# The last three steps of a recommendation tower reordered on three engines, the last tile in pieces

## What was changed

Four things are done. In steps 14, 15 and 16 the tile before the last (`NT - 2`) goes its way in another order: its `flat_linear(.., 4)` and `stats` come one step later than before, its `normalise` and `z_transposes` move to step 15, ScalarE and not VectorE applies gain and bias (`znt_two`), two of its four `top1` groups move behind the last `gram`, and `add_dense` comes behind the loop. The last tile is normalised, transposed and scaled in three pieces of 128 columns, each with a semaphore count of its own and a PSUM bank of its own, and its `top1` goes by input pieces `c` and not by output groups `o`. `top1_dense` and two `top2` steps stand ahead of the transposes of the last tile, two others behind them. The last `top2` writes two banks, so that ScalarE and VectorE each do one half of the last ReLU. Apart from that, the tiles 0 and 1 have their `shuffle` and `z_transposes` ahead of the `transposes` of unit `i+2` in the steps with `k == 2`.

```diff
@@ -219,6 +219,7 @@
         h1_done, h1_ready, h2_done, h2_ready, y_done, y_ready = (
             sem(n) for n in ("h1_done", "h1_ready", "h2_done", "h2_ready", "y_done", "y_ready"))
         stored = sem("stored")
+        znt_part, h2_half = sem("znt_part"), sem("h2_half")
 
         def kof(u):
 
@@ -230,6 +231,16 @@
             if t == NT - 1:
                 return (pq[:, 0:P], pw[0][:, 0:P], pw[1][:, 0:P], pv[:, 0, 0:P])[o]
             return ph[:, o * P:(o + 1) * P]
+
+        def h2_sums(t, o):
+
+            if t == NT - 1:
+                return (ph[:, 0:P], po[:, 0:P])[o]
+            return ph[:, o * P:(o + 1) * P]
+
+        def zt_last(c):
+
+            return (pg[:, 0:P], pv[:, 1, 0:P], po[:, 0:P])[c]
 
         def d_bank(o):
 
@@ -447,7 +458,10 @@
                     mm = pe.transpose(po[:, c * P:(c + 1) * P], zn[:, c * P:(c + 1) * P], pa("ident"))
                 mm.then_inc(znt_done, 1)
 
-
+            def z_transpose_last(c):
+
+                pe.wait_ge(zn_ready, NT + c)
+                pe.transpose(zt_last(c), zn[:, c * P:(c + 1) * P], pa("ident")).then_inc(znt_done, 1)
 
             def top1_dense():
                 t = NT - 1
@@ -463,12 +477,25 @@
                     pe.wait_ge(znt_ready, t + 1)
                     if t == 0:
                         pe.wait_ge(ld_w1, 16 * KD)
-                    elif t < NT - 1:
+                    else:
                         pe.wait_ge(y_ready, t)
                 for c in range(KD):
                     mm = pe.matmul(h1_sums(t, o), w1s[:, c, o * P:(o + 1) * P], znt[:, c, :],
-                                   start=(c == 0 and t < NT - 1), stop=(c == KD - 1), skip_group_check=True)
+                                   start=(c == 0), stop=(c == KD - 1), skip_group_check=True)
                 mm.then_inc(h1_done, 1)
+
+            def top1_last(c):
+
+                t = NT - 1
+                if c < KD - 1:
+                    pe.wait_ge(znt_part, c + 1)
+                else:
+                    pe.wait_ge(znt_ready, t + 1)
+                for o in range(KH):
+                    mm = pe.matmul(h1_sums(t, o), w1s[:, c, o * P:(o + 1) * P], znt[:, c, :],
+                                   start=False, stop=(c == KD - 1), skip_group_check=True)
+                    if c == KD - 1:
+                        mm.then_inc(h1_done, 1)
 
             def top2(t, c):
 
@@ -478,14 +505,17 @@
                 if t == NT - 1 and c == 0:
                     pe.wait_ge(y_ready, t)
                 for o in range(H2 // P):
-                    mm = pe.matmul(ph[:, o * P:(o + 1) * P], w2s[:, c, o * P:(o + 1) * P], h1[:, c, :],
-                                   start=(c == 0 and o == 0), stop=(c == KH - 1), skip_group_check=True)
-                if c == KH - 1:
-                    mm.then_inc(h2_done, 1)
+                    mm = pe.matmul(h2_sums(t, o), w2s[:, c, o * P:(o + 1) * P], h1[:, c, :],
+                                   start=(c == 0 and (o == 0 or t == NT - 1)), stop=(c == KH - 1),
+                                   skip_group_check=True)
+                    if c == KH - 1 and (t == NT - 1 or o == H2 // P - 1):
+                        mm.then_inc(h2_done, 1)
 
             def top3(t):
                 pe.wait_ge(h2_ready, t + 1)
                 for c in range(H2 // P):
+                    if t == NT - 1 and c:
+                        pe.wait_ge(h2_half, 1)
                     mm = pe.matmul(ph[0:1, 0:P], pb("w3")[:, c:c + 1], h2[:, c, :],
                                    start=(c == 0), stop=(c == H2 // P - 1))
                 mm.then_inc(y_done, 1)
@@ -559,9 +589,12 @@
             dense_rows(1)
             for i in range(-2, NU + 1):
                 t, k = i // UPT - 1, i % UPT
+                inner = 0 <= t < NT - 2
                 if 0 < i < NU:
                     expand_bias(i)
                     expand(i)
+                if i == NU - 2:
+                    flat_linear(NT - 2, 4)
                 if 0 <= i - 1 < NU:
                     gram(i - 1)
                 if i == 0:
@@ -580,19 +613,25 @@
                 if 0 < t and k == 2:
                     top2(t - 1, 2)
                     top2(t - 1, 3)
-                if 0 <= t and k == 3:
+                if inner and k == 2:
+                    shuffle(i - 1)
+                    z_transposes(t)
+                if inner and k == 3:
                     top1(t, 0)
+                if i == NU - 1:
+                    z_transposes(NT - 2)
                 if 0 <= i + 2 < NU:
                     transposes(i + 2)
                 if i == -1:
                     zx_weights(0)
-                if 0 <= i - 1 < NU:
+                if i == NU:
+                    top1(NT - 2, 2)
+                    top1(NT - 2, 3)
+                if 0 <= i - 1 < NU and not (inner and k == 2):
                     shuffle(i - 1)
                 if 0 <= t and k == 1:
                     flat_linear(t, 3)
-                if 0 <= t and k == 2:
-                    z_transposes(t)
-                if 0 <= t and k == 3:
+                if inner and k == 3:
                     top1(t, 1)
                 if 0 <= i + 2 < NU:
                     quadratic(i + 2)
@@ -606,27 +645,31 @@
                 if 0 < t < NT - 1 and k == 0:
                     top2(t - 1, 0)
                     top2(t - 1, 1)
-                if 0 <= t and k == 1:
+                if inner and k == 1:
                     flat_linear(t, 4)
                 if 0 < t and k == 2:
                     top3(t - 1)
-                if 0 <= t and k == 3:
+                if inner and k == 3:
                     top1(t, 2)
                     top1(t, 3)
+                if i == NU - 1:
+                    top1(NT - 2, 0)
+                    top1(NT - 2, 1)
             flat_linear(NT - 1, 2)
             flat_linear(NT - 1, 3)
             flat_linear(NT - 1, 4)
+            top1_dense()
             top2(NT - 2, 0)
             top2(NT - 2, 1)
+            z_transpose_last(0)
+            z_transpose_last(1)
+            z_transpose_last(2)
             top2(NT - 2, 2)
             top2(NT - 2, 3)
-            z_transposes(NT - 1)
-            top1_dense()
+            top1_last(0)
+            top1_last(1)
             top3(NT - 2)
-            top1(NT - 1, 0)
-            top1(NT - 1, 1)
-            top1(NT - 1, 2)
-            top1(NT - 1, 3)
+            top1_last(2)
             top2(NT - 1, 0)
             top2(NT - 1, 1)
             top2(NT - 1, 2)
@@ -715,6 +758,28 @@
                                           bias=pb("b2")[:, o:o + 1])
                 last.then_inc(h2_ready, 1)
 
+            def relu2_last():
+                act.wait_ge(h2_done, NT)
+                act.activation(h2[:, 0, :], h2_sums(NT - 1, 0), ACT.Relu, bias=pb("b2")[:, 0:1]).then_inc(h2_ready, 1)
+
+            def znt_affine(c, src):
+                return act.activation(znt[:, c, :], src, ACT.Identity,
+                                      bias=pb("bl")[:, c:c + 1], scale=pb("gl")[:, c:c + 1])
+
+            def znt_two(c):
+                t = NT - 2
+                act.wait_ge(znt_done, t + 1)
+                act.wait_ge(h1_done, KH * t)
+                ins = znt_affine(c, po[:, c * P:(c + 1) * P])
+                if c == KD - 1:
+                    ins.then_inc(znt_ready, 1)
+
+            def znt_last(c):
+                t = NT - 1
+                act.wait_ge(znt_done, NT + c)
+                act.wait_ge(h1_done, KH * t)
+                znt_affine(c, zt_last(c)).then_inc(znt_part, 1)
+
 
             def load_table():
 
@@ -777,15 +842,22 @@
             dense_copy(0)
             for i in range(-2, NU + 1):
                 t, k = i // UPT - 1, i % UPT
+                if i == NU - 1:
+                    std_o(NT - 2)
                 if 0 < i < NU:
                     squares(i, 0)
                     squares(i, 1)
-                if 0 <= t and k == 2:
+                if 0 <= t < NT - 2 and k == 2:
                     std_o(t)
                 if 0 <= i - 1 < NU:
                     zq_base(i - 1)
+                if i == NU - 1:
+                    znt_two(0)
+                    znt_two(1)
                 if 0 < i < NU:
                     std_y(i)
+                if i == NU - 1:
+                    znt_two(2)
                 if 0 <= i + 1 < NU:
                     wt_copy(i + 1)
                 if i == -1:
@@ -820,13 +892,15 @@
                 if i == 1:
                     scale_x_rows()
                     zx_weights_copy()
+            std_o(NT - 1)
+            znt_last(0)
+            znt_last(1)
             relu2(NT - 2)
-            std_o(NT - 1)
             relu1_last(0)
             relu1_last(1)
             relu1_last(2)
             relu1_last(3)
-            relu2(NT - 1)
+            relu2_last()
 
         @block.vector
         def _(dve):
@@ -889,6 +963,27 @@
                 dve.wait_ge(oinv_ready, t + 1)
```

(39 more changed lines are left out.)

## What the kernel has to compute

```python
e = jnp.stack([tbl_0[ids[:, 0]], ..., tbl_25[ids[:, 25]]], axis=1)         # 512 x 26 x 64
x = layer_norm(dense_t @ Wd.T, gd, bd)
y = layer_norm(jnp.einsum('bnd,ed->bne', e, Ws), gs, bs)
y = layer_norm(jnp.einsum('bne,pn->bep', y, Wsi), gsi, bsi)
T = jnp.concatenate([x[:, None, :], jnp.swapaxes(y, 1, 2)], axis=1)          # 33 vectors of 128
Z = jnp.einsum('bnd,bmd->bnm', T, T)
out = layer_norm(Z[:, TRIL_I, TRIL_J] @ Wl.T, gl, bl)                         # the first 384 columns count
h = jnp.concatenate([out * mask, dense_t], axis=1)
h = jnp.maximum(h @ W_top1 + b_top1, 0.0)
h = jnp.maximum(h @ W_top2 + b_top2, 0.0)
y = h @ W_top3
```

## The kernel as it stood

| what | before |
|---|---|
| median of 3 runs | 177.34 us (177.25 to 177.42) |
| profiled execution: time, span | 177.81 us, 176.0 us |
| TensorE (PE) busy | 148.4 us (84%) |
| VectorE (DVE) busy | 114.8 us (65%) |
| ScalarE (ACT) busy | 68.6 us (39%) |
| GpSimd (POOL) busy | 104.0 us (59%) |
| chain that ended last: POOL, issue, PE, DVE | 53%, 19%, 17%, 4% of the span |

### One profiled run, no edit

How to read it: one execution, slowest core, us unless ns; L and a number is a source line. 1 busy time by engine, 2 the same in 40 slices (tenths; PEclk the granted TensorE clock), 3 DMA queues, 4 the chain that set the end, 5 groups by cost and what they waited for, 6 DMA issues and landing times.

```text
span 176.0 us, 5300 instructions
## 1 busy us (share of the span) xinstructions
PE 148.4 (84%) x2211; PEld 101.5 (58%) x2211; DVE 114.8 (65%) x269; ACT 68.6 (39%) x184; POOL 104.0 (59%) x112
## 2 busy tenths in 40 slices
PE   0598899978754998998989899979989998879594
PEld 0473545455434567555677666657856656664592
DVE  0788493988357869668897745869785559740410
ACT  2102755024486345335342534443343536420121
POOL 6777787777777777777777777777777100000000
PEclk9999999999996599999999999999999999999999
DMA  5955765673311355111111111111111000000000
GB/s 168 330 181 187 219 185 145 146 161 80 77 27 32 88 147 149 29 27 23 33 25 34 26 30 26 32 28 28 27 33 25 16 0 4 4 6 0 0 0 0
DMA packets 6965, 12.21 MB, mean 69 GB/s; under 512 B 2445, under 2 KB 2701, under 8 KB 6718
## 3 DMA queue, kind: packets, MB, share of 16 engines
q1 hardware_dynamic: 3470, 8.41, 15.9%
q0 software_dynamic: 3328, 3.41, 10.1%
q10 hardware_dynamic: 144, 0.05, 0.2%
HBM read 11.87 MB, written 0.00 MB: 67 GB/s over the span
## 4 chain that ended last, share of the span: by engine, by line
POOL 53%; issue 19%; PE 17%; DVE 4%; DMA 3%; ACT 2%; POOLq 1%; ACTq 0%; DVEq 0%
POOL emb L321 53%; PE po L435 4%; PE ph L481 3%; DMA emb<-table,idx 2%; DMA first<-starts 1%; PE ph L469 1%; PE pv L390 1%; PE pq L348 1%; PE pg L422 1%; DVE vary L858 1%; PE pg L407 1%; DVE wl L890 1%; PE pw L469 1%; PE pw L368 1%; POOLq L91 1%
## 5 line engine op out<-in xcount | busy, mean ns | idle before, releaser
L321 POOL DMA_INDIRECT emb<-table,idx x104 | 100.8, 969 | 32.1 <-issue 31.2
L858 DVE TENSOR_REDUCE vary<-sq 128x16 f32<-128x512 f32 x32 | 20.4, 677 | 11.0 <-ACT sq L661 11.0
L368 PE MATMUL pw<-sel,emb 128*128 128x192 f32 (+4 forms) x128 | 21.8, 314 | 2.4 <-DVE emb L850 1.9
L661 ACT ACTIVATE sq<-pv 128x512 f32<-128x512 f32 x32 | 17.3, 592 | 13.0 <-PE pv L390 13.0
L368 PEld LDWEIGHTS pw<-sel,emb 128*128 128x128 f32 x128 | 19.3, 192 | 5.0 <-DVE emb L850 3.2
L348 PE MATMUL pq<-g,embt 128*128 128x128 f32 x104 | 16.1, 296 | 5.8 <-ACT embt L644 5.2
L868 DVE TENSOR_TENSOR tt<-pv,invy 128x512 f32<-128x512 f32 x32 | 20.6, 686 | 0.5
L838 DVE TENSOR_TENSOR prod<-pq,emb 128x384 f32<-128x384 f32 (+1 forms) x16 | 9.5, 591 | 16.7 <-PE pq L348 16.6
L407 PEld LDWEIGHTS pg<-tt 128*32 128x32 f32 x1024 | 12.1, 112 | 13.8 <-issue 13.2
L348 PEld LDWEIGHTS pq<-g,embt 128*128 128x128 f32 x104 | 14.0, 202 | 9.0 <-ACT embt L644 6.4
L649 ACT ACTIVATE std<-var,a_sb 128x6 f32<-128x6 f32 (+1 forms) x16 | 4.8, 300 | 33.2 <-DVE var L842 33.2
(11 more groups left out here) (138 smaller groups left out, 198.3 us busy)
## 6 DMA issues: line engine op xcount, KB each, us to landing
wl<-wlt SPq DMA_DIRECT2D x8, 256.0 KB, 2.9
emb<-table,idx POOLq DMA_INDIRECT x104, 2.5
mw<-wlt SPq DMA_DIRECT2D x4, 256.0 KB
wb<-wlt SPq DMA_DIRECT2D x3, 256.0 KB, 3.6
w1s<-w SPq DMA_DIRECT2D x3, 256.0 KB
b_sb<-pack_b SPq DMA_DIRECT2D x1, 648.5 KB, 6.5
dts<-denset SPq DMA_DIRECT2D x1, 512.0 KB, 4.7
w1s<-w SPq DMA_DIRECT2D x1, 512.0 KB, 7.2
```

The source lines that it names most:

```text
L321: pool.indirect_dma_start(emb[:, k, :], None, table, bass.IndirectOffsetOnAxis(ap=idx[:, k:k + 1], axis=0)).then_inc(gathered[u], 16)
L368: mm = pe.matmul(pw[(t * UPT + mm_) % 2][:, (lo - UR * mm_) * PR:(hi - UR * mm_) * PR], lhs, sel[:, c, lo - b0:hi - b0, :].rearrange("p j ...
L661: act.activation(sq[:, s, :], pv[:, s, :], ACT.Square, scale=float(PR) ** -0.5).then_inc(sq_ready, 1)
L858: dve.tensor_reduce(vary[u % 2][:, s * UR:(s + 1) * UR], sq[:, s, :].rearrange("p (b q) -> p b q", q=PR), AX.X, ALU.add).then_inc(vary_rea ...
```

## A guess before measuring

From unit 14's embeddings at 131.38 us, TensorE and the short VectorE and ScalarE links it waits for were taken to bound the end. 0.4 + 1.7 + 0.3 = 2.4 us off 177.34 gives about 175.0 us, range 174.2 to 176.1.

## Timing with the edit

The edit saved 0.75% of the run time.

The changed kernel took 176.27 us (median of 16 runs), against 177.38 us for the kernel before in the same comparison. The ratio is 0.9925, with a 95% interval from 0.9902 to 0.9948: 1.3 us faster (0.0075 x 177.38), where 2.4 us were forecast. On the 177.34 us that the forecast started from, the ratio gives 176.0 us.

What follows compares the result with a forecast made beforehand.

Steps and rivals of the forecast that it cites:

- The rival: Step 15: tile 2's statistics to affine pieces (3.4 us) delay the last pair products; ends at 178.3 us; 5% slower.
- minus 1.7 us: Behind the last linear layer: eight identity matmuls (0.89 us) and half the second layer fill TensorE's 1.81 us wait.
- 0.4 us from the reordered steps: Step 15: half the first layer moves behind the last pair products, into a 0.72 us wait; last shuffle 0.4 us sooner.
- about 0.2 us: Step 14: VectorE freed of tile 2's statistics and normalisation; unit 15's expansion still behind tile 1's third layer; about 0.2 us.
- 0.3 us for the last ReLU in halves: Kernel end: last ReLU took 0.63 us in one engine, TensorE waited 0.72 us; two engines save 0.3 us.

## Afterwards

### Why the kernel became faster, and why by less than forecast

**The main cause.** Most of the gain, 1.34 of the 1.65 us won behind the loop, comes from one exchange in ScalarE's program. Before, the square root of the last tile's variance stood behind a ReLU of the tile before, which waited for the 16 matmuls of the second layer; the variance was there at 163.50 us and the root ran at 164.89. With that exchange alone, and TensorE's order untouched, the tail (the time from the last tile's statistics to the last copy) fell from 11.53 to 10.19 us, by 1.34 us, and TensorE's wait ahead of the transposes from 1.81 to 0.46 us. With the last ReLU also cut into halves on two engines it fell to 9.71 us, 0.48 us more. The whole change reached 9.88 us.

**Right: faster, and at the end of the kernel.** TensorE's wait of 1.81 us ahead of the last transposes was said to be the largest thing to win, and it is where the gain lies. The rival, that tile 2's work in step 15 would hold the last pair products back and make the kernel slower, did not come about: counted from unit 14's quadratic matmuls they started 0.67 us sooner (22.39 us against 23.06).

**Wrong in its mechanism: "minus 1.7 us" because matmuls "now fill" the wait.** The wait was to be filled by the eight identity matmuls, which bring the dense part of the first layer into PSUM, and by half of the second layer. That half is no addition: before, all 16 matmuls of the second layer stood ahead of the transposes, and after it is again 16, eight of the second layer and the eight others. With the eight identity matmuls moved into the wait and ScalarE's order as before, the kernel got slower, 179.45 us against 177.68, and the wait stayed 1.81 us: what is put ahead of the second layer puts off its ReLU, and with it the root. The step that failed is that the wait was taken as given, as time to be filled, when it was made by ScalarE's order. The row that named its cause stood in the trace: ScalarE's root began 1.39 us after its input, right behind a ReLU. The exchange is in the diff, and the new order on TensorE cannot do without it: half of the second layer now stands behind the transposes, so a root behind the ReLU, which needs the whole second layer, would wait for transposes that wait for the root. So it is luck that 1.34 us of the forecast 1.7 came about: the wait went for a reason that the forecast does not name. The size came out lower too. With the root moved and the last ReLU in halves, the rest of what is done behind the loop (the pieces, the matmuls in the wait, the first layer by pieces) lengthens the tail from 9.71 to 9.88 us. Once the root was moved only 0.46 us of wait was left to fill, and the pieces cost something of their own: three normalisations of 128 columns took 1.05 us, one of 384 columns 0.68 us, and the transposes of the pieces, which wait for these one by one, start 0.32 us apart.

The Trainium skill's page "PSUM — Partial Sum Buffer", section "Engine vs sequencer instructions", says that the queues of ScalarE and VectorE are strictly first in, first out; the trace agrees, with a root that stood 1.39 us behind a ReLU that it did not depend on. "Perfetto Trace Analysis", section "Optimization Strategy", of the Trainium skill has one look, on the engine that one wants to speed up, for the semaphore that ends a gap and the instruction that raises it. Here that leads from TensorE's gap to the normalisation and from there to the root. The root's own semaphore had been there for 1.39 us: that last link is program order.

**Wrong: 0.4 us from the reordered steps.** It was said that the last shuffle would come 0.4 us sooner, since twelve matmuls of about 1.4 us would follow the last pair products and take up a wait of 0.72 us; about 0.2 us were counted for the step before, where the expansion of unit 15 came 0.08 us sooner (16.91 us after unit 14's quadratic matmuls, 16.99 before), behind a third layer that now waited 0.99 us for its ReLU, 0.23 before. The last pair products came 0.67 us sooner, but from their start to the shuffle it took 2.23 us (155.51 to 157.74), against 1.48 before (155.62 to 157.10): the twelve took 1.53 us, and the shuffle's input, ready at 156.94, waited 0.80 us for them. So a wait of 0.72 us for the merge became one of 0.80 us for matmuls, and 0.67 - 0.75 is a loss of 0.08 us. With the loop's part of the change alone the kernel took 177.91 us against 177.68, ratio 1.0001 (0.9964 to 1.0038). With six of the twelve behind the shuffle, the stretch from unit 14's quadratic matmuls to the last tile's statistics shrank by 0.47 us, from 30.11 to 29.64, in one execution each.

**Undersized: 0.3 us for the last ReLU in halves.** Put on top of the moved root, the halves shortened the tail by 0.48 us, from 10.19 to 9.71. 0.26 us is the shorter way from ReLU to copy (1.31 to 1.05 us). The other 0.22 us is that the first half starts when its own bank is done, before the other half's last two matmuls, whose step in the trace is 0.22 us.

**The sum.** Forecast: 0.4 + 1.7 + 0.3 = 2.4 us. By the traces: -0.08 (loop, from unit 14's quadratic matmuls to the last tile's statistics) + 1.34 (root) + 0.48 (halves) - 0.17 (the rest of the tail) = 1.57 us. The ratio says 1.3 us, from 0.9 to 1.7 us by its interval, which the traces' sum agrees with. The forecast range ended at 176.1 us: the median of 176.27 us lies just above it, and 0.9925 of the 177.34 us that it started from, 176.0 us, just inside.

**Open.** In the three profiled kernels with the new loop the last gather started between 136.8 and 137.0 us, in the five with the old one between 135.4 and 136.3 us. GpSimd's idle time ahead of its gathers is about the same in all eight (31.9 to 32.2 us), but in the three the gathers themselves took 101.6 to 101.9 us in all, against 100.3 to 101.3 us in the five. One execution of each doesn't show whether the loop's new order slows the gathers or the runs drifted; the ratio of the loop's part alone, 1.0001 (up to 1.0038), rules out a loss of more than about 0.7 us. Whether the shuffle of tiles 0 and 1 does anything by itself was not tried.

### What to carry to other kernels

When a busy engine waits, walk the chain back to an instruction that began later than its last input: that link may be program order, and exchanging two lines there may be all that is needed; here it was worth 1.34 us. Do this before filling the gap with other work, which can push the true cause further back, as it did here (179.45 us against 177.68). Work put ahead of an instruction to use a wait should not be much longer than the wait: for a wait of 0.72 us, six matmuls (0.86 us) ahead of the last shuffle were better by 0.47 us than twelve (1.53 us), in one trace of each.

### What the runs showed of the hardware

With only the eight identity matmuls moved ahead of the second layer, TensorE's granted clock fell to half, from 2.4 to 1.2 GHz, in the tail of the profiled execution. The windows view of that kernel (columns: stretch, its length, busy time and count of TensorE's matmuls and weight loads, VectorE, ScalarE and GpSimd, then the granted clock, the DMA share and GB/s):

```profile
...
162.40:168.90 6.50, 4.08 (x33) 3.37 (x33) 2.96 (x8) 0.81 (x3) 0.00 (x0) 0.98 0.00 0
168.90:172.00 3.10, 3.10 (x16) 3.10 (x16) 0.00 (x0) 0.55 (x2) 0.00 (x0) 0.50 0.00 0
172.00:176.00 4.00, 3.29 (x30) 2.98 (x28) 0.00 (x0) 1.18 (x4) 0.00 (x0) 0.99 0.00 0
...
```

The kernel before, over its tail:

```profile
...
162.60:174.12 11.52, 8.96 (x75) 7.84 (x73) 3.03 (x8) 2.55 (x9) 0.00 (x0) 1.00 0.00 0
...
```

In the stretch at whose end the clock fell TensorE was busy for 4.08 of 6.50 us, with waits of 1.81 and 0.61 us in it; the first layer's next 18 matmuls then took 1.71 us longer than in the kernel before. There a wait of 1.81 us stood in the same place, the identity matmuls ran behind it where the other kernel waited 0.61 us, and the granted clock stayed at 1.00. The slower clock cost more (1.71 us) than all the rest of the move did (0.60 us). That the second wait made the clock fall is inferred from one execution of each kernel and was not tried by itself. The Trainium skill's "TensorE: Matmul & The Clock Gate", section "HAM oscillation — how this bites in real kernels", describes matmul groups that start at the lower clock because waits separate them. The trace agrees in that the matmuls behind the two waits had 0.50 granted from 168.9 to 172 us; the waits of the page's case are longer ones, for DMA.
